# Attention in items of half a query tile, with the reciprocals behind the last maximum

## The edit

An item is now one group and 256 of its 512 queries, so there are 16 items of 16 units. A unit holds two heads of one half of the array by 256 queries by 128 keys, and a step of four units covers two key blocks. An item has 8 maxima, 14 maxima stand before the first score, and the transposes of the next item's maxima (two of 128 x 8) stand at unit 6 of 16. The store of the maxima, the copy, the split and the waits for them go by item; the output copy stays one per group. No reciprocal stands among the maxima any more. The buffer `out` moves into memory that the projections no longer use.

```diff
-SU = KC * GH
-MU = GH * TQ // P
+HALVES = 2
+ITEMS = NG * HALVES
 QB = TQ
-TURN_KC = 5
-
-
-MAXIMA = MU // KC
-LEAD = MU - TURN_KC * MAXIMA
-
-TURN_UNIT = TURN_KC * GH + 2
-
-ORDER = (0, 2, 1, 3)
-UNITS = [(2 * (u // 8) + 1 - u % 2, u // 2 % 4) for u in range(MU)]
+QH = TQ // HALVES
+STEPS = KC // 2
+SU = STEPS * 4
+MU = GH * QH // P
+CH = QH // P
+
+TURN_STEP = 1
+MAXIMA = MU // STEPS
+LEAD = MU - TURN_STEP * MAXIMA
+TURN_UNIT = TURN_STEP * 4 + 2
+
+UNITS = [(2 * (u // 4) + 1 - u % 2, u // 2 % CH) for u in range(MU)]
+
+
+def item_of(w):
+
+    return w // HALVES, w % HALVES
+
+
+def unit_of(p, i):
+
+    return 2 * p + i % 2, i // 2
...
+        neg_max = sb("neg_max", [P, 2, CH, GH], F32)
+        max_rows = sb("max_rows", [GH, 2, QH], F32)
+        max_parts = sb("max_parts", [GH, 2, 2, QH], F16)
...
-            def store_max(n):
-
-                sp.wait_ge(m_split, n + 1)
+            def store_max(w):
+
+                n, half = item_of(w)
+                sp.wait_ge(m_split, w + 1)
                 for slot in range(SLOTS):
                     for r in range(2):
                         row = slot * SLOT + SROWS + r
-                        sp.dma_start(q[row:row + 1, n], max_parts[slot * (MU // SLOTS):(slot + 1) * (MU // SLOTS), n % 2, r, :]
-                                     ).then_inc(max_in[n % 2], 16)
+                        sp.dma_start(q[row:row + 1, n, :, half * QH:(half + 1) * QH],
+                                     max_parts[slot * (GH // SLOTS):(slot + 1) * (GH // SLOTS), w % 2, r, :]
+                                     ).then_inc(max_in[w % 2], 16)
...
-            for n in range(NG):
-                if n > 0:
-                    move_out(n - 1)
-                if n + 1 < NG:
-                    store_max(n + 1)
+            for w in range(ITEMS):
+                if w > 0 and w % 2 == 0:
+                    move_out(w // 2 - 1)
+                if w + 1 < ITEMS:
+                    store_max(w + 1)
             move_out(NG - 1)
...
-            def turn_maxima(n):
-                pe.wait_ge(maxed, n * MU + MU)
-                wait_bank(pe, ("max", n))
-                nc.tensor.transpose(score_bank(("max", n))[0:MU, 0:P], neg_max[:, n % 2, :], ident).then_inc(m_turned, 1)
-
-            def scores(n, kc, i):
-                unit, j = kc * GH + i, ORDER[i]
-                wait_bank(pe, (n, unit))
-                held = rows_of(j, WITH_MAX)
-                nc.tensor.matmul(score_bank((n, unit))[:], k[held, n, kc * P:(kc + 1) * P],
-                                 q[held, n, j // SLOTS, :], start=True, stop=True,
+            def turn_maxima(w):
+                pe.wait_ge(maxed, w * MU + MU)
+                wait_bank(pe, ("max", w))
+                for c in range(CH):
+                    last = nc.tensor.transpose(score_bank(("max", w))[0:GH, c * P:(c + 1) * P], neg_max[:, w % 2, c, :], ident)
+                last.then_inc(m_turned, 1)
+
+            def scores(w, p, i):
+                (n, half), (kc, slot) = item_of(w), unit_of(p, i)
+                use = (w, p * 4 + i)
+                wait_bank(pe, use)
+                held = rows_of(slot, WITH_MAX)
+                nc.tensor.matmul(score_bank(use)[:].rearrange("k (h t) -> k h t", t=QH), k[held, n, kc * P:(kc + 1) * P],
+                                 q[held, n, :, half * QH:(half + 1) * QH], start=True, stop=True,
                                  tile_position=(held.start, 0)).then_inc(s_done, 1)
 
...
-            for n in range(NG):
-                pe.wait_ge(max_in[n % 2], (n // 2 + 1) * (MAX_DMAS * 16))
-                for kc in range(KC):
-                    m0 = MU + LEAD + n * MU + kc * MAXIMA
+            for w in range(ITEMS):
+                pe.wait_ge(max_in[w % 2], (w // 2 + 1) * (MAX_DMAS * 16))
+                for p in range(STEPS):
+                    m0 = MU + LEAD + w * MU + p * MAXIMA
                     halves = [(m, half) for m in range(m0, m0 + MAXIMA) for half in range(T // QB)]
-                    for i in range(GH):
-                        if kc * GH + i == TURN_UNIT and n + 1 < NG:
-                            turn_maxima(n + 1)
-                        scores(n, kc, i)
-                        for m, half in halves[len(halves) * i // GH:len(halves) * (i + 1) // GH]:
-                            if m < NG * MU:
-                                maxima(m, half)
-                        if n == NG - 1 and i % 2 == 0 and kc * 2 + i // 2 < BESIDE:
-                            project(kc * 2 + i // 2)
+                    for i in range(4):
+                        if p * 4 + i == TURN_UNIT and w + 1 < ITEMS:
+                            turn_maxima(w + 1)
+                        scores(w, p, i)
+                        m, half = halves[i]
+                        if m < ITEMS * MU:
+                            maxima(m, half)
+                        if w == ITEMS - 1 and i % 2 == 0 and p * 2 + i // 2 < BESIDE:
+                            project(p * 2 + i // 2)
                         if i % 2 == 0:
                             continue
-                        if kc == 0 and n > 0:
-                            weigh(n - 1, KC - 1, i // 2)
-                        elif kc == 1 and i == 3:
-                            after(pe, out_copied, n)
-                            weigh(n, 0, 0)
-                            weigh(n, 0, 1)
-                        elif kc >= 2:
-                            weigh(n, kc - 1, i // 2)
+                        if p == 0 and w > 0:
+                            weigh(w - 1, STEPS - 1, i // 2)
+                        elif p == 1 and w % 2 == 0:
+                            if i == 3:
+                                after(pe, out_copied, w // 2)
+                                weigh(w, 0, 0)
+                                weigh(w, 0, 1)
+                        elif p > 0:
+                            weigh(w, p - 1, i // 2)
             for part in range(2):
...
-            for n in range(NG):
-                h = n % 2
-                if n >= 5 and n % 2 == 1:
-                    for s in range(SUB):
-                        scale((n - 5) // 2, s)
-                if n == 1:
+            for w in range(ITEMS):
+                h = w % 2
+                pool.wait_ge(m_copied, w + 1)
+                nc.gpsimd.tensor_copy(max_parts[:, h, 0, :], max_rows[:, h, :]).then_inc(m_high, 1)
+                pool.wait_ge(m_high, w + 1)
+                nc.gpsimd.tensor_tensor(max_parts[:, h, 1, :], max_rows[:, h, :], max_parts[:, h, 0, :],
+                                        ALU.subtract).then_inc(m_split, 1)
+                if w == 1:
                     pool.wait_ge(bias_o_in, 16)
                     for s in range(SUB):
                         nc.gpsimd.tensor_tensor(rows[:, s, :], rows[:, s, :], bias_o[:], ALU.add).then_inc(biased, 1)
-                pool.wait_ge(m_copied, n + 1)
-                nc.gpsimd.tensor_copy(max_parts[:, h, 0, :], max_rows[:, h, :]).then_inc(m_high, 1)
-                pool.wait_ge(m_high, n + 1)
-                nc.gpsimd.tensor_tensor(max_parts[:, h, 1, :], max_rows[:, h, :], max_parts[:, h, 0, :],
-                                        ALU.subtract).then_inc(m_split, 1)
-                if n == 0:
+                if w == 0:
                     projections.cosine(pool, LAST_JOB)
                     sine(LAST_JOB)
                     projections.join(pool, LAST_JOB)
                     projections.low(pool, LAST_JOB)
-            for c in (DC - 2, DC - 1):
+            for c in range(DC):
                 for s in range(SUB):
...
-            def copy_maxima(n):
-                act.wait_ge(m_turned, n + 1)
-                after(act, m_split, n - 1)
-                if n >= 2:
-                    act.wait_ge(max_in[n % 2], n // 2 * (MAX_DMAS * 16))
-                nc.scalar.activation(max_rows[:, n % 2, :], score_bank(("max", n))[0:MU, 0:P], ACT.Copy,
+            def copy_maxima(w):
+                act.wait_ge(m_turned, w + 1)
+                after(act, m_split, w - 1)
+                if w >= 2:
+                    act.wait_ge(max_in[w % 2], w // 2 * (MAX_DMAS * 16))
+                nc.scalar.activation(max_rows[:, w % 2, :], score_bank(("max", w))[0:GH, 0:QH], ACT.Copy,
                                      scale=1.0 / ANCHOR).then_inc(m_copied, 1)
...
-            for n in range(NG):
+            for w in range(ITEMS):
                 for unit in range(SU):
-                    kc, i = divmod(unit, GH)
+                    p, i = divmod(unit, 4)
                     if i == 0:
-                        after(act, pv_done, n * KC + kc + 1 - PBUF)
-                    if unit == GH + 1 and n > 0:
-                        copy_output(n - 1)
-                    if unit == 2 * GH and n == 0:
+                        after(act, pv_done, w * STEPS + p + 1 - PBUF)
+                    if unit == 5 and w % 2 == 0 and w > 0:
+                        copy_output(w // 2 - 1)
```

(91 more changed lines are left out.)

## The program it belongs to

```python
x = x + 0.5 * ffn(layernorm(x), w_gate_up, w_proj)
# attention on y = layernorm(x); HQ, HKV, HD = 32, 8, 16
Q, K = rope(heads(y @ Wq.T + bq), heads(y @ Wk.T + bk))
V = heads(y @ Wv.T + bv)
K, V = repeat(K, 4), repeat(V, 4)
w = softmax(Q @ K.T / sqrt(HD))          # over all 1024 keys
x = x + (w @ V) @ Wo.T + bo
x = x + 0.5 * ffn(layernorm(x), w_gate_up, w_proj)
```

## Baseline

| what | value |
|---|---|
| median of 3 runs | 594.01 us (591.57 to 594.1) |
| profiled execution, its own time / span | 594.23 us / 592.1 us |
| busy in the span: PE, DVE, ACT, POOL | 524.4, 416.1, 325.1, 122.4 us |
| L1571 maxima on VectorE, x128 | 148.3 us, mean 1213 ns; eleven in a row took 12.86 us |
| L1553 exponentials on ScalarE, x256 | 138.9 us, mean 596 ns; seventeen in a row took 9.38 us |
| L1579 reciprocals on VectorE, x16 | 14.3 us, mean 925 ns |
| L1525 copy of the turned maxima on ScalarE, x8 | 2.0 us, mean 251 ns |
| load of the output weights, 1024 KB | 6.8 us from issue to landing |

### Its profile

The page is one execution under the profiler, slowest core; times in us unless marked ns, Lnnn a source line. Parts: engine busy times, 40 slices in busy tenths (PEclk is TensorE's granted clock), DMA queues, the critical chain, the costliest instruction groups (busy, mean ns, idle before and its releaser), DMA issues. The chain is left out here.

```text
span 592.1 us, 8680 instructions; the slowest of 8 cores (578.2 to 592.1 us)
## 1 busy us (share of the span) xinstructions
PE 524.4 (89%) x3158; PEld 204.5 (35%) x3158; DVE 416.1 (70%) x690; ACT 325.1 (55%) x599; POOL 122.4 (21%) x121
## 2 busy tenths in 40 slices
PE   1487888988989999996989999999989995999997
PEld 0243333433434455572211222222222232444443
DVE  2999999999999755322488899999996027222223
ACT  4567757757765302111105899988979742333331
POOL 0502323323323321111225200010011012122222
PEclk9999999999999999998555899999999997899999
DMA  7422345222200100005440400000000000000001
GB/s 210 129 70 60 84 124 163 75 70 71 82 28 0 37 0 2 28 27 114 69 106 10 117 20 19 20 2 19 19 19 2 19 19 0 1 0 2 0 2 71
DMA packets 17898, 28.28 MB, mean 48 GB/s; under 512 B 2232, under 2 KB 6712, under 8 KB 17852
## 3 DMA queue, kind: packets, MB, share of 16 engines
q1 hardware_dynamic: 17856, 27.73, 16.6%
HBM read 22.15 MB, written 3.41 MB: 43 GB/s over the span
## 5 line engine op out<-in xcount | busy, mean ns | idle before, releaser
L1571 DVE TENSOR_REDUCE at_neg_max<-at_max_ps 128x1 f32<-128x1024 f32 x128 | 148.3, 1213 | 26.6 <-PE at_max_ps L1371 26.0
L1553 ACT ACTIVATE at_probs<-at_score_ps 128x512 f32<-128x512 f32 x256 | 138.9, 596 | 24.9 <-PE at_score_ps L1387 20.6
L1371 PE MATMUL at_max_ps<-scratch,at_q 48*128 48x512 f16 x256 | 89.2, 436 | 8.9 <-DVE at_neg_max L1571 6.0
L1387 PE MATMUL at_score_ps<-at_q,scratch 50*128 50x512 f16 x256 | 83.2, 397 | 1.2 <-DMA at_q<-at_max_parts 1.2
L1396 PE MATMUL at_out_ps<-at_probs,v 128*32 128x256 f32 x1024 | 82.1, 400 | 0.7 <-ACT at_probs L1553 0.4
L877 POOL TENSOR_TENSOR scratch<-scratch 128x512 f32<-128x512 f32 x30 | 48.3, 1611 | 128.4 <-ACT scratch L806 128.4
L933 PE MATMUL f_up_ps<-late,wt 128*128 128x512 f16 x256 | 60.4, 379 | 10.2 <-DVE scratch L621 10.2
L933 PE MATMUL f_gate_ps<-late,wt 128*128 128x512 f16 x256 | 62.0, 386 | 2.4 <-DVE late L610 1.5
L1110 DVE SCALAR_TENSOR_TENSOR f_h<-f_up_ps,hr_factor,f_gate 128x512 f32<-128x512 f32 x16 | 12.0, 751 | 47.2 <-PE f_up_ps L1161 47.2
L643 DVE SCALAR_TENSOR_TENSOR early<-early 128x512 bf16<-128x512 bf16 x48 | 43.2, 900 | 0.0
L1396 PEld LDWEIGHTS at_out_ps<-at_probs,v 128*32 128x32 f32 x1024 | 21.4, 109 | 52.0 <-issue 26.6
(11 more groups left out here) (160 smaller groups left out, 760.5 us busy)
## 6 DMA issues: line engine op xcount, KB each, us to landing
early<-units SPq DMA_DIRECT2D x48, 256.0 KB, 2.6
rows<-x SPq DMA_DIRECT2D x2, 1024.0 KB, 11.4
w_qkv<-w_qkv_t SPq DMA_DIRECT2D x1, 1536.0 KB, 8.6
q_rows<-late SPq DMA_DIRECT2D x12, 128.0 KB
at_q<-q_rows SPq DMA_DIRECT2D x8, 192.0 KB, 3.4
scratch<-k_rows SPq DMA_DIRECT2D x2, 672.0 KB, 10.4
late<-w_o_t SPq DMA_DIRECT2D x1, 1024.0 KB, 6.8
late<-at_out SPq DMA_DIRECT2D x8, 128.0 KB, 2.7
```

The costliest lines, as they stand in the source:

```text
L1371: done = nc.tensor.matmul(max_ps[m % 2][:, half * QB:(half + 1) * QB], q[held, n, j // SLOTS, c * P:(c + 1) * P], k[held, n, half * QB:(ha ...
L1387: nc.tensor.matmul(score_bank((n, unit))[:], k[held, n, kc * P:(kc + 1) * P], q[held, n, j // SLOTS, :], start=True, stop=True, tile_posit ...
L1553: nc.scalar.activation(probs[:, kc % PBUF, ORDER[i], :], score_bank((n, unit))[:], ACT.Exp, scale=HD ** -0.5).then_inc(exps, 1)
L1571: nc.vector.tensor_reduce(neg_max[:, n % 2, column:column + 1], max_ps[m % 2][:], AX.X, ALU.max, negate=True).then_inc(maxed, 1)
```

## Measured

Slower: a run takes 1.2% more time than it did.

The changed kernel takes 600.38 us (median) against 593.36 us of the kernel before, timed beside it; the ratio is 1.0117, 95% interval 1.0072 to 1.0162. The profiled execution took 596.65 us with a span of 594.9 us, before 594.23 and 592.1. Both profiles show core 5, and in both its granted clock was already 0.50 in the 10 us from 280 us on, so the two can be set side by side.

What follows compares the result with a forecast made beforehand. It took three engines to be in near balance in the middle of attention. Terms of +4.7, +0.8, -5.6 and about +3.5 us gave about +3.4 us together, so 597.5 us, range 588 to 606.

Steps and rivals of the forecast that it cites:

- Items of the middle: Twelve middle items of attention, each with a longer handover chain, at 10.2 us instead of 9.81: +4.7 us.
- strongest way to the other side: Middle handovers: transfers of fewer, longer pieces land sooner, items fall to 9.4 us, time about 586 us; faster had 0.28.
- First group: Second item's maxima queue behind the last query chunk's store and reload and the 1 MB output weights: about +3.5 us.
- Start: First store of maxima moves up until SyncE has issued the query reload, at 306.35 instead of 311.94: -5.6 us.
- Last group: One more handover in the last group of attention: +0.8 us.
- Reciprocals: Among the maxima of attention's groups, eight reciprocals leave VectorE's path; no size of its own in the sum.

## Review

### Why the direction was right and two terms were not

The main cause of the loss is one wait. An item is half a group, 256 of its 512 queries; in the changed kernel the second item's first score stands still until its maxima are stored beside the queries. SyncE issues that store behind three other entries: the store of the last chunk of queries, that chunk's reload (which waits for its store) and a 1 MB load of the output weights. ScalarE's gap there is 8.13 us, and TensorE then runs its first 7 us at a granted clock of 0.50. The first group, from its first exponential to that of the second group, takes 30.96 us instead of 21.14 (medians of the cores). With this one store, and the split that it needs, moved ahead of the chunk the first group takes 21.76 us and the kernel 587.93 us, 0.9935 (0.990 to 0.997) of the kernel before, where the change as made takes 600.38, 1.0117 (1.0072 to 1.0162).

The prediction was 597.5 us, slower, in a range of 588 to 606. Of the two larger losses in its sum, the first, the items in the middle, cost next to nothing, and the second, the place of the second item's store, cost more than both together. That the total came out was luck: on the core that both profiles show, middle, last group, start and first group were put at +4.7, +0.8, -5.6 and +3.5 us and measured +0.3, +1.7, -7.8 and +9.2, and both add up to +3.4. Point by point, on that core:

- **Items of the middle: 10.2 us expected, 4.7 us slower in all; 9.84 us measured, 0.3 us slower.** This step failed. It took the chain from the transpose of the maxima to the next score to grow by 0.75 us, to 6.9, and to set the length of every item after 3.3 us up to the transpose. The pieces did grow: the copy from 0.25 to 0.36 us, the subtraction from 0.42 to 0.66. But the four transfers were faster by 0.5 us (558 ns an issue instead of 654). Into the next group the chain took 6.21 us; into the second half of a group it took 6.99, and there TensorE was not idle ahead of the score. From 340 to 460 us TensorE's waits for these transfers, 1.2 us in five places before, are gone from its list. The prediction's strongest way to the other side, that transfers of fewer, longer pieces land sooner and the handover hides, named this mechanism; it came half true, since items did not fall to the 9.4 us of VectorE's eight maxima.
- **First group: +3.5 us expected, +9.2 measured.** The cause was named rightly, the size was not. The prediction gave its 3.5 us without adding up the queue: the chunk's store and reload keep SyncE from 316.24 to 321.54 and the weights follow, so that the store was issued 4.8 us after its data were ready and used 6.7 us after that. With the weights' load alone moved behind the small transfers the second item came 3.0 us earlier (medians of the cores) and 5.39 us of the wait were left, which is the order of SyncE's queue. The clock was not in the sum at all.
- **Start: 5.6 us earlier expected, 7.8 measured.** The first store of maxima was issued at 304.62 instead of 311.94, 7.3 us earlier; 1.85 us of that were there already at an earlier reload (297.92 instead of 299.77), so the change brought 5.5. On this core the step held: the store follows the reload by 0.05 us. It was read on one of the cores whose granted clock was 0.50 from 280 us on; on the others the first exponential came only 2.7 us earlier, and there the change cost 9 us.
- **Last group: +0.8 us expected, +1.7 measured** (24.63 instead of 22.95 us).
- **Reciprocals: off VectorE's path.** Right, and with no figure of its own in the sum. With the reciprocals alone moved in the kernel before, the six middle groups took 112.48 us instead of 117.63 and the kernel 0.9923 of its time.

So the change holds two halves of opposite sign in the middle groups: moving the reciprocals is worth 5.2 us with whole groups (3.8 us with the small items, measured by putting them back), and the smaller items cost about that again: 117.96 us against 112.48 with whole groups and the same place for the reciprocals, 5.5 us. ScalarE's timeline shows where in a pair of items. The changed kernel:

```profile
406.23 7.73 ACT L1574 ACTIVATE at_probs<-at_score_ps 128x512 f32<-128x512 f32 x14 [0.68 <-PE at_score_ps L1406]
414.23 0.60 ACT L1574 ACTIVATE at_probs<-at_score_ps 128x512 f32<-128x512 f32 x1 [0.27 <-PE at_score_ps L1406]
414.72 0.36 ACT L1545 ACTIVATE at_max_rows<-at_score_ps 4x256 f32<-4x256 f32 x1
414.98 4.98 ACT L1574 ACTIVATE at_probs<-at_score_ps 128x512 f32<-128x512 f32 x9
420.23 2.81 ACT L1574 ACTIVATE at_probs<-at_score_ps 128x512 f32<-128x512 f32 x5 [0.27 <-PE at_score_ps L1406]
```

The kernel before:

```profile
371.63 0.60 ACT L1553 ACTIVATE at_probs<-at_score_ps 128x512 f32<-128x512 f32 x1 [0.17 <-PE at_score_ps L1387]
...
377.63 2.81 ACT L1553 ACTIVATE at_probs<-at_score_ps 128x512 f32<-128x512 f32 x5 [0.38 <-PE at_score_ps L1387]
```

A pair of items has gaps of 0.68, 0.27 and 0.27 us where a whole group has 0.17 and 0.38, and one copy of maxima more; the pair takes 19.65 us (420.23 - 400.58), a group without reciprocals 18.73 (377.63 - 358.90). The gap of 0.68 comes in the first half of a group, whose item takes 10.1 us, in the step in which the transposes and a double set of value matmuls stand together. That this coincidence makes the gap was read from the order of the instructions and not tried, so why smaller items cost 5.5 us stays argued.

### What to carry to other kernels

When an item is halved, the next item's data are needed in half the time, and whatever shares an in-order transfer queue with them may now stand in front: list the queue's entries between the moment the data are ready (317.29 us here) and the moment they are needed, and add the waits inside them. The first item deserves its own sum, apart from the steady state, since one-time loads meet there. Two changes made at once are worth separating: here moving the reciprocals alone gave 0.8%, while both halves together lost 1.2% through a single store's place and gained 0.65% with that store moved. And where the metric is the slowest core, look at the others too: here they lost 9 us where it lost 3.

### What was unexpected of the hardware

- Four small transfers of 1 KB each, from two partition rows of 512 B, were issued in 2.47 us; of 2 KB each, from eight rows of 256 B, in 2.72 us. From the first issue to the use behind them 3.4 us passed instead of 3.9, though twice as many such transfers are made in all.
- A gap of 8 us without matmuls cost more than itself: the granted clock was 0.77 in its seven full microseconds and 0.50 in the next seven, in which three pairs of exponentials started 1.92 and 2.04 us apart instead of 1.1 (fourteen exponentials in a row took 7.73 us at 1.00).
- The granted clock also fell without such a gap: in the kernel with the second store moved, one core ran at 0.50 from 450 to 460 us, with TensorE busy 8.91 of the 10 us before, and its last group took 30.7 us instead of 24.64. What lowered it stays open.
- The cores differ before attention already: in 280 to 290 us the granted clock was 0.50 on two of eight cores before and on four after, 1.00 on the others. In the kernel before these two end attention 10 and 13 us behind the median of the others (478.18 and 480.85 us against 468.05). What decides it stays open; it stands ahead of the change.
